# Key loads moved into the next group's first chunks, and more denominators of the last chunk summed by DMA

### What does this kernel compute?

```python
a = jnp.einsum('bhnd,bhmd->bhnm', q, k) ** 4      # q, k rotated and layer-normed
a = jnp.tril(a)
denom = jnp.sum(a, axis=-1, keepdims=True)
out = jnp.einsum('bhnm,bhmd->bhnd', a / denom, v)
```

### What was edited?

In chunk 7 the steps with i % 3 == 1 (nine of the 28 below the diagonal) are summed by DMA, where it was those with i % 4 == 2 (seven); chunk 2 and chunks 3 to 6 stay as they were. In the list of SyncE's events for groups 1 to 3, the loads of keys and values of chunks 3 to 7 stand at steps 2.6, 6.6, 10.6, 14.6 and 18.6 of the group that uses them, where they stood at -11.5, -7.5, -3.5, 0.5 and 4.5; those of chunks 0 to 2 stay at -23.5, -19.5 and -15.5.

```diff
         by_dma = [st for st in range(S) if st not in diagonals and
-                  (steps[st][1] % 3 == 1 if 3 <= steps[st][0] < NCH - 1 else steps[st][0] >= 2 and steps[st][1] % 4 == 2)]
+                  (steps[st][1] % 3 == 1 if steps[st][0] >= 3 else steps[st][0] == 2 and steps[st][1] % 4 == 2)]
...
-            later += [(LAST_START - S + BPC * c + BPC - 1 + WEIGH_LAG + 1.5, load_keys, c, 0) for c in range(NCH)]
+            later += [(LAST_START - S + BPC * c + BPC - 1 + WEIGH_LAG + 1.5 if c < 3 else BPC * (c - 3) + 2.6, load_keys, c, 0) for c in range(NCH)]
```

### What does the profiler show before the change?

How to read it: one execution, slowest core, us unless ns; L and a number is a source line. 1 busy time by engine, 2 the same in 40 slices (tenths; PEclk the granted TensorE clock), 3 DMA queues, 4 the chain that set the end, 5 groups by cost and what they waited for, 6 DMA issues and landing times. The chain is left out here.

```text
span 2806.7 us, 59140 instructions
## 1 busy us (share of the span) xinstructions
PE 2751.9 (98%) x24144; PEld 1312.9 (47%) x24144; DVE 2077.5 (74%) x2202; ACT 1693.1 (60%) x2207; POOL 498.3 (18%) x418
## 2 busy tenths in 40 slices
PE   8999999999999999999999979999999999999999
PEld 6888733333333333333333334455555555555554
DVE  5777789998999989999999966655555555555555
ACT  5777688999998989898999944322222222222222
POOL 4888701211122101121112101000000000000000
PEclk9999999999999999999999999999999999999999
DMA  5444558878678867778568643110101010101000
GB/s 176 126 113 116 136 133 178 199 158 191 152 169 183 174 148 170 176 167 186 140 143 184 123 111 117 46 46 1 45 1 46 1 45 1 46 0 46 1 16 16
DMA packets 218291, 296.57 MB, mean 106 GB/s; under 512 B 96304, under 2 KB 145456, under 8 KB 216496
## 3 DMA queue, kind: packets, MB, share of 16 engines
q0 software_dynamic: 40896, 148.92, 25.1%
q1 hardware_dynamic: 177136, 143.99, 18.4%
HBM read 111.97 MB, written 42.20 MB: 55 GB/s over the span
## 5 line engine op out<-in xcount | busy, mean ns | idle before, releaser
L1078 ACT ACTIVATE squares<-pair_ps 128x1024 f32<-128x1024 f32 (+3 forms) x1152 | 1037.8, 965 | 83.0 <-PE pair_ps L959 76.6
L1281 DVE TENSOR_TENSOR powers<-squares 128x2048 f32<-128x2048 f32 x404 | 906.4, 2286 | 73.2 <-ACT squares L1078 71.3
L959 PE MATMUL pair_ps<-first_q,shared 128*32 128x512 f16 (+3 forms) x9216 | 636.7, 363 | 11.5 <-ACT squares L1078 5.1
L979 PE MATMUL pair_ps<-powers,shared 128*32 128x512 f32 (+3 forms) x4608 | 554.4, 558 | 0.8 <-ACT squares L1078 0.7
L959 PEld LDWEIGHTS pair_ps<-first_q,shared 128*32 128x32 f16 x9216 | 238.2, 97 | 616.1 <-issue 439.9
L998 PE MATMUL pair_ps<-powers,ones 128*32 128x512 f32 (+3 forms) x3552 | 417.0, 546 | 0.0
L1625 ACT ACTIVATE shared<-ring,unscale 128x512 f32<-128x512 f32 x128 | 87.9, 687 | 513.9 <-PE ring L1531 513.9
L1545 PE MATMUL y_ps<-w_down,kept 128*128 128x512 f16 x1488 | 328.3, 381 | 0.0
L1702 DVE SCALAR_TENSOR_TENSOR hid<-ring,unscale,shared 128x512 f32<-128x512 f32 x128 | 96.0, 750 | 289.3 <-ACT shared L1625 285.2
L1135 POOL DMA_DIRECT2D power_sum<-powers x216 | 186.5, 916 | 677.2 <-DVE powers L1281 383.8
L1545 PEld LDWEIGHTS y_ps<-w_down,kept 128*128 128x128 f16 x1488 | 146.2, 98 | 177.7 <-issue 6.7
(11 more groups left out here) (193 smaller groups left out, 3205.8 us busy)
## 6 DMA issues: line engine op xcount, KB each, us to landing
power_sum<-powers POOLq DMA_DIRECT2D x264, 512.0 KB, 5.8
shared<-qk_scr SPq DMA_DIRECT2D x128, 128.0 KB, 4.9
first_q<-qk_scr SPq DMA_DIRECT2D x128, 128.0 KB, 3.6
x_in<-in_x SPq DMA_DIRECT2D x32, 256.0 KB, 2.9
v_scr<-v_out SPq DMA_DIRECT2D x32, 256.0 KB, 2.5
qk_scr<-qk_round SPq DMA_DIRECT2D x32, 256.0 KB, 2.4
qk_scr<-qk_rest SPq DMA_DIRECT2D x32, 256.0 KB, 2.5
shared<-v_scr SPq DMA_DIRECT2D x32, 256.0 KB, 5.3
```

The source lines that it names most:

```text
L959: mm = pe.matmul(score_pair[g, u][r * D:(r + 1) * D, h, n0:], k_stack[i // BPC][:, hh, m0:m0 + D], q_stack[j % QBUF][:, hh, n0:], start=Tr ...
L979: mm = pe.matmul(sums_pair[g, j][hh * D:(hh + 1) * D, 0, n0:], v_grp[:, i, hh * D:(hh + 1) * D], both(powers, st, POWBUF)[:, hh, n0:], sta ...
L1078: act.activation(half(squares, u, SQBUF)[:, :, n0:], score_pair[g, u][:, :, n0:], ACT.Square).then_inc(squares_ready, 1)
L1281: dve.tensor_tensor(pw[:, :, :], sq[:, :, :], sq[:, :, :], ALU.mult).then_inc(dve_powers, 1)
```

### How fast was the old version?

| | us or share |
|---|---|
| median of 3 runs | 2808.05 |
| the profiled execution: its time / its span | 2808.44 / 2806.7 |
| TensorE matmul busy | 2751.9 (98%) |
| VectorE busy | 2077.5 (74%) |
| ScalarE busy | 1693.1 (60%) |
| granted TensorE clock, mean | 0.993 |
| squares, ScalarE L1078, x1152 | 1037.8 |
| powers, VectorE L1281, x404 | 906.4 |
| scores, TensorE L959, x9216 | 636.7 |
| numerators, TensorE L979, x4608 | 554.4 |
| denominators, TensorE L998, x3552 | 417.0 |
| DMA sums, 512 KB each, x264, issue to landing | 5.8 (median) |
| q0, the DMA queue of the sums: MB, share of 16 engines | 148.92, 25.1% |

### What was predicted before the run?

In chunk 7 TensorE was taken as the fullest engine, only just ahead of VectorE and ScalarE. From 2808.05 us, 6.3 gained and 0.3 lost to queueing gave 2802.0 us, range 2797.0 to 2808.5.

### Did it help?

The edit hardly moved the run time (+0.3%).

The change made the kernel slower: 2817.35 us in the median of 8 runs (2814.87 to 2820.7), against 2809.11 us before (8 runs beside them), a ratio of 1.003 with a 95% interval of 1.002 to 1.004. The profiled execution took 2815.01 us, its span is 2813.3 us, and the mean granted clock is 0.992.

A forecast was written before the change was run, and what follows sets the result against it.

The forecast's parts named there:

- The gain in chunk 7: Chunk 7 of each group: two denominator steps off TensorE free 0.79 us each, 6.3 us over four groups.
- Loads had to leave chunk 7 for the closer sums: Chunk 7: sums every 6.8 us too slow beside key loads (landing 7.5 us median), but five of eight loads leave.
- That move costs and gives little by itself: Next group's first chunks: moved key and value loads, needed far later, lose only 0.3 us to queueing.
- The share of 0.70: DMA share in the next group's first chunks, where the loads go and no sums were said to run.
- The way to the other side: Group starts: loads delay packing, spreading and query loads 3 us in three groups, VectorE swallows most gain: 2813 us; slower 0.12.

### Why was the prediction wrong?

The kernel was said to take 2802 us, 0.2% less; it took 2817.35 us against 2809.11, 0.3% more, outside the range and the other way.

**Main cause.** The change put loads of keys and values ahead of small, urgent DMAs in SyncE's program order. SyncE issues DMAs in that order, and the packing of a chunk's denominators is a set of four 2 KB DMAs. In groups 1 to 3 the packing of the denominators of chunks 0 and 1 goes out behind the issue of the loads of chunks 4, 5 and 6, and VectorE, which has the reciprocal of the packed denominators between two steps' powers, waited 21.6 us for it where it had waited 5.0 us. The chunk in which this falls lost 16.8 us. With the loads of chunks 4 to 7 put behind those packings and the rest of the change the same, the waits were 3.3 us and the kernel took 2803.1 us against 2809.6 us before, a ratio of 0.9975 (0.9965 to 0.9985). With the load of chunk 6 alone put behind the packing of chunk 1 it took 2808.86 us. That packing landed as slowly then as in the change, 6.4 to 9.8 us after its first issue, but VectorE waited for it only 0, 0 and 0.5 us in the three groups, where it had waited 3.0, 3.0 and 4.1: the traffic lengthens the waits, and the late issue makes them.

**The gain in chunk 7: the mechanism held in groups 0 to 2, and the sum came out partly by luck.** Two denominator steps a group taken off TensorE at 0.79 us each were to give 1.6 us a group, 6.3 us in all; chunk 7 got 7.0 us shorter. In groups 0 to 2 it was 1.7, 1.5 and 1.7 us ahead at step i = 27, as forecast, and 1.5, 0.5 and 1.7 us at its end. Group 3 gained 3.3 us, more than the 2.0 us that two steps cost TensorE at 0.99 us each. There some 3.2 us came within one step, and a wait of VectorE for ScalarE's squares of before is gone (its timeline, before):

```profile
1622.50 2.29 DVE L1281 TENSOR_TENSOR powers<-squares 128x2048 f32<-128x2048 f32 x1 [2.46 <-ACT squares L1078]
```

In this chunk VectorE also prepares weights of the MLP, and the prediction did not treat it apart; how the wait came to go is not shown. Too much in group 3 made up for too little in group 1.

**Loads had to leave chunk 7 for the closer sums: right, but three leave it and not five.** The prediction said that sums every three steps (6.8 us) would be too slow beside the loads, and that five of eight loads leave. Only those of chunks 3 to 5 do: those of chunks 6 and 7 stood at steps 0.5 and 4.5 of the next group already, and moved on to 14.6 and 18.6. With the added sums alone, loads in place, the kernel took 2828.06 us, 18.5 us more than before: the sums landed in 8.0 us in the median late in chunk 7, against 6.0 us with the loads gone, the ring of powers did not come free, and VectorE waited 29.8 us for sums. The Trainium skill ("DMA: Bandwidth & Descriptors", section "Queues, rings and completion order") says that each DMA engine takes turns between the queues that have work for it. Sums and loads are on two queues here, and the 8.0 us against 6.0 agree in direction.

**"That move costs and gives little by itself", priced at 0.3 us: this is the step that failed.** The reasoning was that the keys are needed far later, that no sums run at their new place, and that the DMA share there was 0.70. The first holds. The second does not: the loads of chunks 6 and 7 went to steps 14.6 and 18.6, in chunk 2, which has sums at its steps i = 2 and 6. The share of 0.70 was that of 1000 to 1020 us, chunks 0 and 1, while the loss fell in chunk 2, where before the share was lower still (0.39 and 0.49). None of the three prices the move.

What counted was the position in an in-order list, not the deadline of the loads or the room on the DMA engines: issuing the five loads of one of chunks 4 to 6 occupied SyncE for 2.4 to 5.4 us, and the packing of chunk 1, which before went out 0.1 us after its totals, went out 7.1, 5.0 and 6.7 us after them. With the moved loads alone the kernel took 2825.93 us, 16.3 us more than before. In place of 0.3 us the move cost 16.8 us in chunk 2. The trace of the kernel before held the warning: VectorE waited for chunk 0's packing there already, 5.0 us in all, so this packing had no slack left, and chunk 1's had 4.1 to 5.5 us in groups 1 to 3.

**The way to the other side was named and priced too low.** The prediction had loads holding up the packing by 3 us in each of three groups, and most of the gain swallowed by VectorE, 2813 us. It was 4.7 to 6.2 us a group, at two waits each, and the gain was not swallowed. (Its own sum does not swallow most of it either: 2808.05 + 9 us is 2817, so 2813 leaves 4 us of the 6.3 standing.) It deserved more than a chance of 0.12, as the trace could have placed each issue beside the reciprocal that waits for it.

The two parts together: moved loads alone cost 16.3 us, sums alone 18.5 us, both 8.2 us. The added sums are worth having only with loads moved out of chunk 7, and the pair was worth 6.5 us only once the loads stood behind the packings. Even then chunk 7 kept 3.4 us of its 7.0, as VectorE waited 4.7 us for a late sum in group 2.

### What carries over to other kernels?

When transfers without a near deadline are moved in an engine's in-order list, look at what is issued right behind them: price the move by the issue time ahead of each small transfer that someone waits for, and by how much slack its reader has, not by the bytes or the idle share of the DMA engines. Put bulk loads directly behind such a transfer rather than ahead of it. And a chain of accumulating DMAs that holds buffers was safe here as long as each landed, with all other traffic of that stretch, in less time than the interval between them: 8.1 us at 9, 6.0 at 6.8, but not 8.0 at 6.8.

### What did the runs show of the hardware that was not expected?

- The time to issue a DMA is not constant. A load of 128 KB took SyncE mostly 0.43 us to issue in the kernel after, but one of chunk 5 in group 1 took 1.66 us. One chunk's five loads took 2.4 us (chunk 4), 3.6 us (chunk 5) and 4.5 us (chunk 6) in group 1, and up to 5.4 us (chunk 6, group 3). With the packing put ahead of the load of chunk 6, it was the packing that took longer, 4.34 us for its four small DMAs where it had taken 2.42 us, and the load behind it took 3.6 us. So it does not hang on the kind of DMA alone; the reason is not shown. The Trainium skill ("DMA: Bandwidth & Descriptors", section "Issuing engines are not separate DMA queues") calls the issuing time usually small relative to the DMA itself. For one load the trace mostly agrees, with 0.43 us beside a landing time of 5.0 us in the median; five in a row hold up what stands behind them for 2.4 us and more all the same.
- The four packing DMAs of chunk 1, 2 KB each, landed in 4.9 to 6.2 us in group 2 of the kernel after (issued between 1042 and 1046 us), where before they took 2.1 to 4.4 us. The five loads issued just ahead of them landed in 6.5 to 8.8 us, those issued at 1034 us in 3.4 to 4.1 us. A small transfer amid loads was not a quick one here.

```profile
DMA to landing us min/median/max: 4.9/5.6/6.2
```

- In 1020 to 1040 us of the kernel after the granted clock was 0.91 in the mean; in the same 20 us of the kernel before it was 1.00 (busy by stretch, after and then before). It was at the lower level, 1.2 GHz, for 3.4 us, after TensorE had stood idle for 2.42 us for ScalarE's squares (stretch and timeline, after):

```profile
1020.00:1040.00 20.00, 17.57 (x248) 6.93 (x244) 14.44 (x13) 14.88 (x21) 0.75 (x2) 0.91 0.49 122
1020.00:1040.00 20.00, 19.32 (x284) 7.00 (x276) 17.22 (x14) 17.56 (x23) 1.10 (x2) 1.00 0.39 120
...
1033.00:1036.00 3.00, 3.00 (x40) 1.48 (x36) 2.67 (x3) 2.96 (x4) 0.00 (x0) 0.50 0.50 158
...
1032.63 0.98 PE L959 MATMUL pair_ps<-first_q,shared 128*32 128x512 f16 x8 [2.42 <-ACT squares L1078]
```

Group 1 lost 4.7 us in its chunk 2 with the clock at its full level throughout. What part of the 16.8 us the clock is can't be told apart, as the waits alone account for 16.6 us.
